# The node stage of the last two chunks in groups of two tiles instead of four

## The edit

Before, every chunk was cut into groups of at most four tiles. Now the first six chunks still are, and the last two, of four tiles each, are cut into two groups of two. `AFTER`, the number of rounds that a group waits for, follows from its last tile. So do the number of groups, the order that `plan()` makes, and the number of stores of rows to the output, one for each group of the last two chunks.

```diff
 ENDS = [10, 17, 24, 31, 36, 41, 45, 49]
-STEP = 4
 CHUNKS = list(zip([0] + ENDS, ENDS))
-PARTS_OF = [-(-(t1 - t0) // STEP) for t0, t1 in CHUNKS]
+
+STEPS = [4] * (len(ENDS) - 2) + [2, 2]
+PARTS_OF = [-(-(t1 - t0) // step) for (t0, t1), step in zip(CHUNKS, STEPS)]
 GROUPS = [(c, t0 + (t1 - t0) * i // k, t0 + (t1 - t0) * (i + 1) // k)
           for c, ((t0, t1), k) in enumerate(zip(CHUNKS, PARTS_OF)) for i in range(k)]
 AFTER = [min(R, -(-(a1 * 128 * NE // N + RE) // RE)) for c, a0, a1 in GROUPS]
...
-        PW, PL, PR, PV = PS[7][:, 0:256], PS[7][:, 256:256 + STEP * E], PS[7][:, 288:384], PS[7][:, 384:512]
+        PW, PL, PR, PV = PS[7][:, 0:256], PS[7][:, 256:256 + max(STEPS) * E], PS[7][:, 288:384], PS[7][:, 384:512]
```

## The computation

```python
xn = layernorm(x)
msg = (xn @ W)[src] * norm_src[src][:, None]
agg = segment_sum(msg, dst, N)
x = x + relu(agg * norm_dst[:, None] + b)
xt = layernorm(x)
top_p, top_idx = top_k(softmax(xt @ Wr + br), 2)
weights = top_p / top_p.sum(-1)
y[e] = gelu((layernorm(xt) * ln_g[e] + ln_b[e]) @ W1[e] + b1[e]) @ W2[e] + b2[e]
out = x + sum(weights[i] * y[top_idx[i]] for i in (0, 1))
```

## Where the time went without the edit

| what | us |
|---|---|
| median of the runs | 1682.87 |
| lowest and highest | 1682.25, 1686.16 |
| the profiled execution's own time | 1680.62 |
| its span | 1679.1 |
| PE busy | 1197.9 |
| DVE busy | 943.6 |
| ACT busy | 610.4 |
| POOL busy | 1111.6 |

### One profiled run, no edit

How to read it: one execution, slowest core, us unless ns; L and a number is a source line. 1 busy time by engine, 2 the same in 40 slices (tenths; PEclk the granted TensorE clock), 3 DMA queues, 4 the chain that set the end, 5 groups by cost and what they waited for, 6 DMA issues and landing times. The chain is left out here.

```text
span 1679.1 us, 26638 instructions
## 1 busy us (share of the span) xinstructions
PE 1197.9 (71%) x9098; PEld 988.7 (59%) x9098; DVE 943.6 (56%) x2434; ACT 610.4 (36%) x1218; POOL 1111.6 (66%) x1112
## 2 busy tenths in 40 slices
PE   6954566656439545995599659879859677799991
PEld 5954344545138224983498348758638565689981
DVE  8996456556525352656265735764736468654440
ACT  4954011121023003541354135525225244556660
POOL 5105777777777777777777777777777767723334
PEclk9999566657569557996799679979969888899996
DMA  6038866665456437874787478668568589987761
GB/s 185 1 86 260 267 216 204 210 198 182 144 198 213 109 107 255 286 232 120 260 288 233 120 256 300 211 216 287 160 242 266 176 260 284 342 270 250 245 189 20
DMA packets 147196, 350.47 MB, mean 209 GB/s; under 512 B 25860, under 2 KB 96038, under 8 KB 130676
## 3 DMA queue, kind: packets, MB, share of 16 engines
q1 hardware_dynamic: 85784, 205.26, 35.8%
q0 software_dynamic: 54912, 137.10, 28.0%
q10 hardware_dynamic: 6364, 6.40, 1.2%
HBM read 290.68 MB, written 59.89 MB: 209 GB/s over the span
## 5 line engine op out<-in xcount | busy, mean ns | idle before, releaser
L804 POOL DMA_INDIRECT gt<-zt,srcI x832 | 831.4, 999 | 261.5 <-issue 177.9
L1124 PE MATMUL ps<-gt,S 128*128 128x257 f16 x1664 | 346.3, 330 | 197.5 <-DMA gt<-zt,srcI 194.3
L1124 PEld LDWEIGHTS ps<-gt,S 128*128 128x128 f16 x1664 | 202.1, 151 | 296.9 <-DMA gt<-zt,srcI 281.4
L1210 PE MATMUL ps<-xe,w1b 128*128 128x256 f16 x2688 | 344.1, 282 | 32.8 <-DVE xe L1612 22.5
L1225 PE MATMUL ps<-w2b,hT 128*128 128x256 f16 x2688 | 319.4, 277 | 9.7 <-DVE yb L1635 6.6
L1071 ACT ACTIVATE h<-ps,cb 128x256 f32<-128x256 f32 x448 | 227.1, 557 | 247.1 <-PE ps L1210 244.5
L1210 PEld LDWEIGHTS ps<-xe,w1b 128*128 128x128 f16 x2688 | 269.8, 101 | 75.3 <-DVE xe L1612 28.9
L1618 DVE SCALAR_TENSOR_TENSOR hT<-h,cb,hT 128x512 f16<-128x512 f32 x224 | 167.3, 749 | 239.7 <-ACT hT L1075 239.0
L1225 PEld LDWEIGHTS ps<-w2b,hT 128*128 128x128 f16 x2688 | 266.8, 99 | 45.0 <-issue 10.9
L1075 ACT ACTIVATE hT<-h,cb 128x512 f16<-128x512 f32 x224 | 161.7, 722 | 7.3
L1041 ACT ACTIVATE aT<-ps 128x256 f32<-128x256 f32 x98 | 37.2, 380 | 304.9 <-PE ps L1155 304.9
(11 more groups left out here) (253 smaller groups left out, 1250.3 us busy)
## 6 DMA issues: line engine op xcount, KB each, us to landing
w1b<-ws SPq DMA_DIRECT2D x56, 1024.0 KB, 5.6
w2b<-ws SPq DMA_DIRECT2D x56, 1024.0 KB
ws<-w2b SPq DMA_DIRECT2D x16, 1024.0 KB, 4.9
xb<-xs SPq DMA_DIRECT2D x56, 258.0 KB, 7.7
gt<-zt,srcI POOLq DMA_INDIRECT x832
ys<-yb SPq DMA_DIRECT2D x34, 256.0 KB, 7.4
w1b<-in_L_ffn_W SPq DMA_DIRECT2D x8, 1024.0 KB, 8.4
hT<-in_L_ffn_W SPq DMA_DIRECT2D x8, 1024.0 KB, 13.1
```

What stands on the lines that cost most here:

```text
L804: e.indirect_dma_start(out=gt[:, i % NG, :], out_offset=None, in_=zt, in_offset=bass.IndirectOffsetOnAxis(ap=srcI[:, c, r:r + 1].bitcast(u ...
L1124: inst = e.matmul(PS[r % 2][:, 0:257], S[:, r % NS, :, c], gt[:, i % NG, part * 257:part * 257 + 257], start=(c == 0 and part == 0), stop= ...
L1210: inst = e.matmul(UP[n % 2][:, z * BS:(z + 1) * BS], w[:, l, kk, j * 128:(j + 1) * 128], xe[m % 2][:, k, kk, :], start=(kk == 0 and l == 0 ...
```

## Timing with the edit

Change in run time: +0.36%.

The changed kernel takes 1688.66 us (median) where the kernel before takes 1683.13 us in the same comparison; the ratio is 1.0036, with a 95% interval of 1.0024 to 1.0049. It is slower by 0.36%, or 6 us.

What follows compares the result with a forecast made beforehand. The prediction took GpSimd's queue of indirect transfers, then the chain of the gives, as the bound. From 1682.9 it took 4 us, 2 for the reads' start and 2 for less disturbed gives, to 1679 us, range 1669 to 1688.

Steps and rivals of the forecast that it cites:

- The reads of the combine stage, and behind them the chain of the gives, set the end: On GpSimd: the reads run without a gap until 1466.72, then the give chain fills the time to 1679.1.
- The reads begin when the data of the last gather has been multiplied: On GpSimd: the last gather is issued at 1341.47; the reads begin only when its data has been multiplied, at 1351.08.
- The loads of weights come earlier and the last gather lands sooner, for 2 us: At the last gather, landing after 8.08 us against 2.85 earlier: earlier weight loads give some 2 us back.
- A slower kernel would come from the earlier loads of weights, with the buffers of the gathers running out: Last gathers: earlier weight loads meet more, buffers run out, up to 5 us twice, 1692 us; chance of slower 0.17.
- Only two tiles behind the last round save 11 us of the last chunk's node stage: Last chunk's node stage, 23.0 us between norms: half the tiles save 11 us, little of it on the path.
- The added passes on VectorE, about 6 us each, fit into its gaps: On VectorE: two more passes through the norms and the logits, about 6 us each, for which it has gaps.
- The feed-forward blocks run earlier and disturb the gives less, for 2 us: At the later gives: the feed-forward blocks run earlier and disturb them less, for 2 us more.

## Afterwards

### Why the prediction was wrong

The forecast was a gain of 4 us, to 1679 us; measured was a loss of 6 us. The main cause: the store of the last block that is written out and read back, block 33, stands behind the loads of block 36 in SyncE's queue. SyncE waits there 12.7 us for a weight buffer, the store goes out 10.3 us after its row is ready, and the reads of the combine stage, which need it, start at 1360.3 us instead of 1351.1. With this store alone put ahead of those loads the changed kernel took 0.9971 of the time of the kernel before (0.9955 to 0.9988) instead of 1.0036. With such a late store put into the kernel before, the reads started 9.0 us later and it took 10.4 us more (1.0064).

Point by point:

- *The reads of the combine stage, and behind them the chain of the gives, set the end.* Right in the main. In the changed kernel, in the kernel before and in the kernel before with the late store, 327 to 328 us lie between the first read and the end of the span; what delays the reads delays the end. In the other four kernels it is 322 to 327 us, so the start of the reads doesn't set the end to the microsecond.
- *The reads begin when the data of the last gather has been multiplied.* This is the step that failed. It holds in the kernel before, where the store of block 33 went out at 1332.9 us. But the reads have a second condition, that this store has landed, and the prediction didn't look at how near it was. The change alters the list of work on every engine, and there the store had about 15 us to lose (an estimate: issued at 1332.9, it landed 2.2 us later, and with the 1.2 us from landing to first read of the changed kernel the reads could have started at 1336). In the changed kernel the last gather was multiplied at 1349.0 us, earlier than before, and the reads waited for 11 us more.
- *The loads of weights come earlier and the last gather lands sooner, for 2 us.* Not shown. In the changed kernel the last gather landed after 4.52 us instead of 8.08, but was issued 2.5 us later, and was multiplied 1.25 us earlier; with the store ahead it was multiplied 0.4 us later than in the kernel before. Single executions differ by more than that: two traced ones, of kernels alike up to there, were 5.6 us apart at the first scatter of the chunk before last.
- *A slower kernel would come from the earlier loads of weights, with the buffers of the gathers running out.* The kernel is slower, but not by this: in the last 46 us of the gathers none was issued after an idle time of more than 0.31 us.
- *Only two tiles behind the last round save 11 us of the last chunk's node stage.* Right by itself: with the store ahead the stretch from the first to the second norm took 12.9 us instead of 23.0. In the changed kernel as it is it took 19.9, since VectorE stood 8.08 us at a combine whose read had started late, with the last tile's work behind it. As forecast, hardly any of this lies on the path.
- *The added passes on VectorE, about 6 us each, fit into its gaps.* Right for the time: they are all there in the kernel with the store ahead, which is faster than the kernel before. They were sized somewhat high, as VectorE's busy time grew by 9 us for both. One of them held back the row of block 33 by up to 1.7 us, which didn't count once the store went out at once.
- *The feed-forward blocks run earlier and disturb the gives less, for 2 us.* The direction fits and the size was too small. With the store ahead the reads start within 0.7 us of the kernel before, and the kernel is 0.29% or 5 us faster; from the first give to the end it took 190.7 us instead of 197.1. In the changed kernel as it is this stretch took 195.7 us, and with the change in one of the two chunks alone 190.0 to 193.2 us. That earlier blocks are the reason was not isolated, nor why the changed kernel has so little of the gain.

So the sum is a gain of 5 us, by the number close to the forecast 4, and a loss of 11 us (1.0036 against 0.9971) that the forecast lacked. That the gain comes so close is partly luck: half of the 4 us was to come from an earlier start of the reads, which with the store ahead was no earlier. The loss goes when the store is moved, but the late start of the reads is not all of it: between the traces with and without the move the reads start 8.5 us apart and the spans end 14.2 us apart, with most of the rest in the gives. Taken apart, the groups of two of the chunk before last alone gave 0.9978. Those of the last chunk alone gave 1.0035 with the store behind the loads of blocks 34 and 35, and 0.9980 with it ahead of them.

On plain transfers issued by different engines, the Trainium skill (DMA: Bandwidth & Descriptors, section Issuing engines are not separate DMA queues) says that spreading them saves only the sequencer's time to initiate a DMA, "usually small relative to the DMA itself". The trace agrees on this time: issuing a load or the store kept SyncE for 0.36 to 0.64 us, and the store's transfer took 5.68 us. The 10.3 us that the store lost are another thing, the wait of the load ahead of it for a buffer; no run here issued the store from another engine.

### What to carry to other kernels

Where one list orders the work of all engines, a change of sizes also changes who stands behind whom, and a transfer that much else waits for can end up behind one that stands at a wait. List every condition of the step that sets the end, with the time at which each was met, not only the one that came last; the slack of the second is what a reordering can use up. When a small change costs time without adding work on the path, compare the issue queues first: one move of a store showed here that the change itself is a gain.

### What the runs showed of the hardware

The same store of 256 KB took between 2.2 and 11.51 us from its issue to its landing. The shares are the busy time of the core's 16 DMA engines while it was under way.

| kernel | loads that SyncE issued near it | us to landing | DMA busy |
|---|---|---|---|
| before | none in the 30 us before | 2.2 | 0.66 |
| before, late store | none in the 16 us before | 2.27 | 0.40 |
| changed | one of 1 MB 0.4 us before, one of 1 MB 0.7 us after | 5.68 | 0.93 |
| last chunk alone | some 3.6 MB in the 5 us before | 11.51 | 0.89 |

So the place of this store in the queue went with both times, the time until it was issued and the time to its landing. That the loads around it are what made the landing slow was not tried by itself; other transfers were under way in each case.
